# Two convolutions and a block fit: single passes written as 64x32 products, and the fit's result added to the output by accumulating DMAs

### What is the reference?

```python
out = relu(conv2d_same(x, w1, b1))              # 3x3, 16 -> 16 channels
y = conv2d_same(out, w2, b2) + x
# layer 1
x_left = pad(y[..., :W - 1], left=1)            # y shifted by one column
xc = y - x_left
In_max = abs(xc).max()                          # over everything
x1 = part_quant1(xc, In_max, 8)
# only image 0 of x1 is used: in 8x8 blocks all 16 channels are fitted by
# least squares on channels 0 and 1 and a constant; rounded, and kept where
# the squared error of the block is <= 10
rr = rr.reshape(...)[None]                      # one image, 16 channels
return rr + x_left                              # the same rr for all 16 images
```

### What was edited?

A pass is "alone" when its first convolution is a tip, or when it has only one convolution, and that one exact. Such a pass is now made of 64x32 products only: a front (the middle 32 columns of the kernels), a back (the outer 32) and the tails, the back running beside the tails after a wait for the front. All outputs are stored as soon as y is there, the first 16 too, and the fit's result is added to them in DRAM by one accumulating DMA each, which GpSimd issues once the store has landed; y_scratch, ot and rt go, and y has 4 buffers instead of 3. x's low part is a subtraction on GpSimd instead of VectorE, and x isn't scaled by 16 any more (the kernel's scale takes it). The scratches of the differences and of channels 0 and 1 are laid out by chunks of 128 columns, so that each chunk is read in one piece and written in four. Some semaphores are joined.

```diff
+ADD_AFTER = 4
...
-XR, XYR, XS, HC, YR, OR, RR, DR = 5, 3, 5, 6, 3, 2, 2, 2
...
+XR, XYR, XS, HC, YR, DR = 5, 3, 5, 6, 4, 2
...
-X_SCALE, W1_SCALE, W2_SCALE = 2.0 ** 4, 2.0 ** 6, 2.0 ** 10
-Z_SCALE = X_SCALE * W1_SCALE
+W1_SCALE, W2_SCALE = 2.0 ** 10, 2.0 ** 10
+Z_SCALE = W1_SCALE
...
-        p.ab_scr = p.dram("ab_scratch", [2, OWN, W], BF16)
+        p.ab_scr = p.dram("ab_scratch", [2, NW, OWN, CW], BF16)
...
     def load_base(self, sp):
-        for ch in range(2):
-            sp.dma_start(self.db[:, ch, :, :], self.d_own[ch].rearrange("h (g w) -> g h w", w=GW)).then_inc(self.b_in, 16)
+        for n in range(NW):
+            for ch in range(2):
+                sp.dma_start(self.db[BASES * n:BASES * n + BASES, ch, :, :],
+                             self.d_own[n][ch].rearrange("h (g w) -> g h w", w=GW)).then_inc(self.b_in, 16)
 
     def store_base(self, sp):
         sp.wait_ge(self.b_quant, 1)
-        for ch in range(2):
-            sp.dma_start(self.p.ab_scr[ch].rearrange("h (g w) -> g h w", w=GW), self.ab[:, ch, :, :]
-                         ).then_inc(self.b_stored, 16)
+        for n in range(NW):
+            for ch in range(2):
+                sp.dma_start(self.p.ab_scr[ch, n].rearrange("h (g w) -> g h w", w=GW),
+                             self.ab[BASES * n:BASES * n + BASES, ch, :, :]).then_inc(self.b_stored, 16)
 
...
-        cols = slice(k * CW, (k + 1) * CW)
-        sp.dma_start(self.cd[:, k % 2, :, :], self.d_own[:, :, cols]).then_inc(self.c_in, 16)
+        sp.dma_start(self.cd[:, k % 2, :, :], self.d_own[k]).then_inc(self.c_in, 16)
         for ch in range(2):
-            of = self.p.ab_scr[ch:ch + 1, :, cols].broadcast_to([C, OWN, CW])
+            of = self.p.ab_scr[ch:ch + 1, k].broadcast_to([C, OWN, CW])
             sp.dma_start(self.ca[:, ch, :, :], of).then_inc(self.c_in, 16)
...
         def store(u):
-            sp.wait_ge(added, adds(u))
-            sp.dma_start(p.out[u.pair, u.b], ot[:, u.o % OR, :, :]).then_inc(stored[u.o % OR], 16)
-
-        def hold(u):
             sp.wait_ge(y_done, u.o + 1)
-            sp.dma_start(y_scr[u.o], yt[:, u.o % YR, :, 0:W]).then_inc(held[u.o % YR], 16)
+            sp.dma_start(p.out[u.pair, u.b], yt[:, u.o % YR, :, 0:W]).then_inc(stored[u.o % YR], 16)
 
         def store_diff(u):
             i = u.o % DR
             sp.wait_ge(y_diff, u.o + 1)
             for half in range(2):
                 row = TILE * u.b + BLOCK * (1 - half)
-                sp.dma_start(d_scr[:, row:row + BLOCK, :].rearrange("c r w -> r c w"),
-                             diff[64 * half:64 * half + 64, i, 0, :]).then_inc(d_stored[i], 16)
+                for n in range(NW):
+                    sp.dma_start(d_scr[:, n, row:row + BLOCK, :].rearrange("c r w -> r c w"),
+                                 diff[64 * half:64 * half + 64, i, 0, n * CW:n * CW + CW]).then_inc(d_stored[i], 16)
 
...
-        def load_final(v):
-            u, i = plan.outs[v], v % 2
-            if v >= 2:
-                sp.wait_ge(f_stored[i], v // 2 * 16)
-            else:
-                fit.all_stored(sp)
-                for s in range(YR):
-                    sp.wait_ge(held[s], held_in(s))
-            sp.dma_start(ot[:, i, :, :], y_scr[v]).then_inc(f_in[i], 16)
-            sp.dma_start(rt[:, i, :, :], rr_scr[u.b]).then_inc(f_in[i], 16)
-
-        def store_final(v):
-            u = plan.outs[v]
-            sp.wait_ge(f_done, v + 1)
-            sp.dma_start(p.out[u.pair, u.b], ot[:, v % 2, :, :]).then_inc(f_stored[v % 2], 16)
-
...
         def add_result(u):
-            i, n = u.o % OR, result(u)
-            pool.wait_ge(y_done, u.o + 1)
-            pool.wait_ge(r_in[n % RR], 16 * (n // RR + 1))
-            if u.o - OR >= HELD:
-                pool.wait_ge(stored[i], stores_upto(plan.outs[u.o - OR]))
-            else:
-                pool.wait_ge(f_stored[i], HELD // 2 * 16)
-            nc.gpsimd.tensor_tensor(out=ot[:, i, :, :], in0=yt[:, u.o % YR, :, 0:W], in1=rt[:, n % RR, :, :],
-                                    op=ALU.add).then_inc(added, 1)
+
+            if u.o == 0:
+                fit.all_stored(pool)
+            pool.wait_ge(stored[u.o % YR], stores_upto(u))
+            pool.dma_start(p.out[u.pair, u.b].rearrange("p i w -> p (i w)"), rr_scr[u.b].rearrange("p i w -> p (i w)"),
+                           accum_op=ALU.add, max_dma_last_dim=2 * W).then_inc(added, 16)
+
+        def split(u):
+            pool.wait_ge(x_high, u.e + 1)
+            nc.gpsimd.tensor_tensor(out=data(xl, u.e % XS), in0=xt[:, u.e % XR, :, :], in1=data(xh, u.e % XS),
+                                    op=ALU.subtract).then_inc(x_low, 1)
 
...
+            if t + 3 < N and steps[t + 3].exact:
+                split(steps[t + 3])
...
+            u = t - LAG - ADD_AFTER
+            if 0 <= u < N and steps[u].o is not None and not steps[u].held:
+                add_result(steps[u])
+            if (v := fit_at.final(t, 0)) is not None:
+                add_result(plan.outs[v])
...
-            nc.scalar.activation(data(xh, u.e % XS), xt[:, u.e % XR, :, :], ACT.Copy, scale=X_SCALE).then_inc(x_high, 1)
+            nc.scalar.activation(data(xh, u.e % XS), xt[:, u.e % XR, :, :], ACT.Copy).then_inc(x_high, 1)
...
+            alone = tip or (v is None and z_exact) or (u is None and y_exact)
...
+            def next_tiles():
+                if more and u.exact:
+                    pe.wait_ge(x_high, u.e + 3)
+                    pe.wait_ge(x_low, u.e + 3)
+                elif more:
+                    bx_landed(pe, plan.quad(u, 1))
+                if y_exact:
+                    pe.wait_ge(h_low, v.e + 3)
+                elif v is not None:
+                    pe.wait_ge(bh_done, v.k + 3)
+
+            def y_front(j):
+                done = front if j == ny - 1 else None
+                kernel = w_of(y_terms, j, CONV2, MIDDLE)
+                product(UPPER, Q1, ya, kernel, h_of(j, 0), done=done)
+                product(LOWER, Q3, ya, kernel, h_of(j, 0), done=done)
+                kernel = w_of(y_terms, j, CONV2_TURNED, MIDDLE)
+                product(UPPER, Q0, yb, kernel, h_of(j, 1), done=done)
+                product(LOWER, Q2, yb, kernel, h_of(j, 1), done=done)
+
+            def y_back(j):
+                kernel = w_of(y_terms, j, CONV2, TIP_A)
+                product(UPPER, Q0, ya, kernel, h_of(j, 0), last=j == ny - 1)
+                product(LOWER, Q2, ya, kernel, h_of(j, 0), last=j == ny - 1)
+                kernel = w_of(y_terms, j, CONV2_TURNED, TIP_B)
+                product(UPPER, Q1, yb, kernel, h_of(j, 1), last=j == ny - 1)
+                product(LOWER, Q3, yb, kernel, h_of(j, 1), last=j == ny - 1)
+
+            def z_front(j):
+                done = front if j == nz - 1 else None
+                kernel = w_of(z_terms, j, CONV1, MIDDLE)
+                product(LOWER, Q1, za, kernel, x_of(j, 0), done=done)
+                product(UPPER, Q3, za, kernel, x_of(j, 0), done=done)
+                product(LOWER, Q0, zb, kernel, x_of(j, 1), done=done)
+                product(UPPER, Q2, zb, kernel, x_of(j, 1), done=done)
+
+            def z_back(j):
+                kernel = w_of(z_terms, j, CONV1, TIP_A)
+                product(LOWER, Q0, za, kernel, x_of(j, 0), last=j == nz - 1)
+                product(UPPER, Q2, za, kernel, x_of(j, 0), last=j == nz - 1)
+                kernel = w_of(z_terms, j, CONV1, TIP_B)
+                product(LOWER, Q1, zb, kernel, x_of(j, 1), last=j == nz - 1)
+                product(UPPER, Q3, zb, kernel, x_of(j, 1), last=j == nz - 1)
+
+            def z_tip(j):
+                done = z_conv if j == nz - 1 else None
+                product(LOWER, Q0, za, w_of(z_terms, j, CONV1, TIP_A), x_of(j, 0), last=j == nz - 1, done=done)
+                product(LOWER, Q1, zb, w_of(z_terms, j, CONV1, TIP_B), x_of(j, 1), last=j == nz - 1, done=done)
+
+            if alone:
+                terms = max(nz, ny)
+                for j in range(terms):
+                    if v is not None:
+                        y_front(j)
+                    if whole:
+                        z_front(j)
+                    if tip:
+                        z_tip(j)
+                next_tiles()
+                for j in range(2):
+                    y_back(j) if v is not None else z_back(j)
+                pe.wait_ge(front, fronts + 4)
+                for j in range(terms):
+                    if j + 2 < terms:
+                        y_back(j + 2) if v is not None else z_back(j + 2)
+                    if v is not None:
+                        y_tail_a(j)
+                        y_tail_b(j, done=y_conv if j == ny - 1 else None)
+                    else:
+                        z_tails(j, done=z_conv if j == nz - 1 else None)
+                return owns, fronts + 4
...
-                if j < nz and tip:
-                    end = z_conv if j == nz - 1 else None
```

(128 more changed lines are left out.)

26 lines of the change are left out of this document (6 added, 20 removed).

### Where does the old version spend its time?

One profiled execution on the slowest core, in us unless ns is written; L12 is line 12 of the kernel. 1 busy time (PEld: TensorE's weight loads), 2 busy tenths in 40 slices (PEclk: granted clock), 3 DMA queues, 4 the chain that ended last, 5 costly groups with the idle time before them and its releaser, 6 DMA issues.

```text
span 1877.1 us, 77056 instructions; the slowest of 8 cores (1850.9 to 1877.1 us)
## 1 busy us (share of the span) xinstructions
PE 1747.6 (93%) x35068; PEld 759.6 (40%) x35068; DVE 1568.8 (84%) x1001; ACT 1323.1 (70%) x1364; POOL 1366.9 (73%) x882
## 2 busy tenths in 40 slices
PE   7899999999999899989999899999999989989895
PEld 3444344443344344434443333343344444444442
DVE  4786999979887989698887987888887887987983
ACT  4555788887888688878888777777788654655551
POOL 0334789988898889977998776888886375575573
PEclk8999999999999999999999999999999999999998
DMA  6788776669666866686767988898964485785662
GB/s 182 216 246 94 119 111 98 95 101 147 98 92 97 140 98 100 102 142 96 102 92 122 182 190 166 167 191 165 194 103 84 152 268 189 251 266 202 214 228 92
DMA packets 192344, 281.24 MB, mean 150 GB/s; under 512 B 22640, under 2 KB 153872, under 8 KB 192016
## 3 DMA queue, kind: packets, MB, share of 16 engines
q0 software_dynamic: 122496, 121.65, 45.4%
q1 hardware_dynamic: 69248, 154.61, 26.4%
q10 hardware_dynamic: 272, 0.00, 0.0%
HBM read 349.47 MB, written 48.39 MB: 212 GB/s over the span
## 4 chain that ended last, share of the span: by engine, by line
PE 78%; issue 12%; POOL 7%; DMA 1%; DVE 1%; ACT 1%; POOLq 0%; ACTq 0%; SPq 0%; DVEq 0%
PE P L1077 78%; POOL ot_a L915 4%; POOL early_a L904 3%; DMA bias_a<-in_b 1%; ACT hh_a L1020 0%; DVE xl_a L1249 0%; DMA xy_a<-in_own 0%; DVE hl_a L1259 0%; ACT P L987 0%; DVE most_d_a L1292 0%; ACT xh_a L981 0%; ACT y_a L1030 0%; POOLq L912 0%; DVE yt_a L1273 0%; DVE maxes_a L1278 0%
## 5 line engine op out<-in xcount | busy, mean ns | idle before, releaser
L1077 PE MATMUL P<-x_a,w_a 64*32 64x512 f16 (+1 forms) x14736 | 1224.0, 382 | 30.4 <-issue 28.5
L1077 PE MATMUL P<-hh_a,w_a 64*64 64x512 f16 (+1 forms) x10944 | 1138.3, 383 | 30.9 <-issue 22.5
L938 POOL TENSOR_TENSOR early_a<-y_a 128x1024 f16<-128x1024 f16 x456 | 865.5, 1905 | 204.2 <-ACT y_a L1030 165.4
L1077 PEld LDWEIGHTS P<-hh_a,w_a 64*64 64x64 f16 (+1 forms) x10944 | 420.1, 98 | 685.7 <-issue 427.0
L1292 DVE TENSOR_REDUCE most_d_a<-early_a 128x1 f32<-128x2048 f16 x228 | 520.4, 2283 | 107.7 <-POOL early_a L938 107.3
L1024 ACT ACTIVATE hh_a<-P,bias_a 128x1024 f16<-128x1024 f32 x400 | 445.6, 1114 | 233.8 <-PE P L1077 232.4
L1284 DVE TENSOR_REDUCE most_x_a<-x_a 128x1 f32<-128x2048 f16 x232 | 528.3, 2279 | 0.5
L1077 PEld LDWEIGHTS P<-x_a,w_a 64*32 64x32 f16 (+1 forms) x14736 | 472.9, 97 | 90.7 <-issue 46.3
L1030 ACT ACTIVATE y_a<-P,bias_a 128x1024 f16<-128x1024 f32 x456 | 507.8, 1113 | 0.0
L904 POOL TENSOR_TENSOR early_a<-yt_a 128x1024 f32<-128x1024 f32 x64 | 124.2, 1942 | 281.7 <-DVE yt_a L1273 181.9
L1077 PE MATMUL P<-hh_a,wh_a 64*64 64x512 f16 (+1 forms) x1536 | 263.4, 387 | 11.3 <-DVE hl_a L1259 8.0
(11 more groups left out here) (108 smaller groups left out, 1178.1 us busy)
## 6 DMA issues: line engine op xcount, KB each, us to landing
x_a<-in_x POOLq DMA_DIRECT2D x232, 512.0 KB, 6.2
xt_a<-in_x SPq DMA_DIRECT2D x72, 512.0 KB, 6.8
xy_a<-in_own SPq DMA_DIRECT2D x64, 512.0 KB, 8.0
out<-ot_a SPq DMA_DIRECT2D x64, 512.0 KB, 4.1
rt_a<-rr_scratch SPq DMA_DIRECT2D x40, 512.0 KB, 8.7
y_scratch<-yt_a SPq DMA_DIRECT2D x16, 512.0 KB, 10.1
ot_a<-y_scratch SPq DMA_DIRECT2D x16, 512.0 KB, 7.6
rr_scratch<-xt_a SPq DMA_DIRECT2D x64, 64.0 KB, 6.3
```

The source lines that it names most:

```text
L938: nc.gpsimd.tensor_tensor(out=d16[:, u.m % DC, :, :], in0=y[:, :, 1:W + 1], in1=y[:, :, 0:W], op=ALU.subtract).then_inc(bd_done, 1)
L1077: mm = nc.tensor.matmul(P[to, :], kernel[rows, :], src[rows, :], start=first, stop=last, skip_group_check=True)
```

### What were the times without the change?

| what | value |
|---|---|
| median of 3 runs | 1872.81 us (1863.03 to 2010.0) |
| the profiled execution's own time | 1878.94 us |
| its span, slowest core | 1877.1 us |
| TensorE (PE) busy | 1747.6 us, 93% |
| VectorE (DVE) busy | 1568.8 us, 84% |
| ScalarE (ACT) busy | 1323.1 us, 70% |
| GpSimd (POOL) busy | 1366.9 us, 73% |
| PE in the chain that ended last | 78%, "issue" 12% |
| PE waited for "issue" | 77.8 us in 70 waits, the longest 3.5 us |
| PE waited for the low parts that VectorE makes | 8.0 us |
| VectorE's split of x (L1249), one, from 1510 to 1800 us | 1947 ns |
| VectorE busy from 1600 to 1700 us | 90.20 us |
| VectorE busy from 1700 to 1800 us | 83.30 us |
| GpSimd's result add (L915), one | 2.3 us, mean 3221 ns from 1510 to 1800 us |
| GpSimd's difference (L904), one | 1917 ns |
| ScalarE's seed write (L987), one | 1.09 us |
| ScalarE's rounding of x (L981), one | 1.05 us |
| DMA landing: out, x, xy, rr_scratch | 4.1, 6.8, 8.0, 8.7 us |
| DMA share from 1600 to 1700 us | 0.77 |

### What was predicted before the run?

The order of TensorE's passes was taken to set the time (busy 93% of the span). Gains of 35 (tip passes), 10 (other single passes) and 2 (split), less 7, net 40 us: 1832 us forecast, range 1808 to 1860.

### Faster or slower?

Slower: a run takes 5.2% more time than it did.

The changed kernel took 1964.08 us (median of 4 runs, 1960.8 to 1976.07) against 1871.41 us: ratio 1.0523, 95% interval 1.0455 to 1.059. The ratio leaves out executions in which the cores of one die ran at a lower clock, such as the one of 2010.0 us of the kernel before. 1832 us had been forecast.

The account below looks back on a forecast made before the run.

Parts of the forecast that it names:

- the sum: Whole kernel: net gain 35 + 10 + 2 - 7 = 40 us, giving 1832 us.
- the strongest way to the other side: Exact passes: 64 accumulating transfers, each costing three loads' DMA time, delay some 48 by 1 us: 1885 us; slower 0.08.
- The single passes: Passes with one full convolution, rewritten as 64x32 products: 35 us from 8 tip passes, 10 us from 10 others.
- less 3 for more instructions: TensorE: some 650 more products bring one or two more issue gaps of 2 to 3 us, costing 3 us.
- A pass with a tip: At a run's last tile, 8 passes: from 10.17 to about 5.7 us, 4.4 us gained each, 35 us together.
- ScalarE's limit: In tip passes ScalarE's mask, relu, rounding and two seeds take 5.5 us and set the time, about 5.7 us.
- The single ones: The 10 other single passes, 3 at the start where x is still being rounded: 1 us each, 10 us.
- The split of x on GpSimd: Exact part: the 1.95 us split moves from VectorE to GpSimd, replacing a result add; 2 us gained.
- the held results leave the sweep: The 16 held results leave the middle, held to be off the path; no gain counted.
- The end: After the last store lands (4.1 us), GpSimd's accumulating transfer must be issued before the last reduction and land: 4 us cost.

### Why was the prediction wrong?

**The main cause is the load that the 64 accumulating transfers put on the DMA engines in the exact runs.** With them left out, and the rest of the change kept, the kernel took 1800.15 us, ratio 0.9574 to the kernel before, against 1.0523 with them: 9.5%. One transfer of 512 KB, which reads the result and adds it to the output, takes 4.9 us of all 16 engines, worked out from the share of its queue; a plain load or store of 512 KB took 1.6 us before. An exact output needs x, residual, store and addition: 3 x 1.6 + 4.9 = 9.7 us of DMA, where it came every 7.9 us on average before (371.0 us for 47 outputs, 6.4 us in an ordinary pass). It now comes every 9.9 us (466.6 / 47), close to what the DMA engines take. The engines went from 71.1% to 99.6% busy, and everything that shares them came late: loads of x landed in 19.1 instead of 5.8 us, and TensorE stood 113.2 us instead of 19.8 in gaps with no wait that the profile shows. In the trace 26 of the 30 longer ones, 79 us, end 1.2 to 1.5 us after a 16 KB instruction packet has landed, which points to its own instructions as what came late; that last link was not isolated by a run. The two longest, 31 us, end when GpSimd has made x's low part. The Trainium skill (DMA: Bandwidth & Descriptors, "SWDGE vs HWDGE vs iDMA") says that each DMA engine takes turns among its internal queues. That loads, stores and instruction packets all came late agrees with it; the trace doesn't show the turns.

With the idle time the clock fell too: TensorE ran at 1.2 GHz for 103 of 467 us in the later exact runs, for 14 of 335 without the transfers and 9 of 371 before. For the same products it was busy 345 us with the transfers and 309 without. No run shows what would be left of the loss at the full clock.

**More than half of it comes only with the accumulation.** With a plain copy of the same 512 KB from DRAM to DRAM in its place (2.3 us of all engines) the ratio was 0.9975, 4.0 points above the run without; the accumulation added 5.5 more. It differs from the copy in the adding, in its packets (about 1 KB for 4 KB), and in that GpSimd stands before some of the transfers; which of these counts wasn't tried.

**The step that failed: the sum put the transfers' load on the DMA engines in the exact runs at nothing.** It counted 4 us for them, at the end. The prediction did name the load, as the strongest way to the other side, with a chance of 0.08 for slower: if an accumulating transfer took as much DMA time as three loads, x and residuals would come late by 1 us in some 48 passes, 1885 us in all. The condition came true almost exactly, 4.9 / 1.6 = 3.1 loads. The price was wrong there too: from 334.5 us without the transfers to 466.6 us, 132 us for 47 outputs, is 2.8 us each, not 1. It was a guess at lateness where a sum of the engines' time per output was to be had: three loads and one worth three more are 6 x 1.6 = 9.6 us, already above the pace of 7.9 us, so that the excess can't be hidden. Even a sum that fits is no safe one. With half of each transfer (2.0 us, so 3 x 1.6 + 2.0 = 6.8 us per output) the kernel ran at 8.0 us per output, for 7.1 without any transfer; 2.7 of the 9.5 points were left.

**The single passes were priced well.** They were to give 45 us, less 3 for more instructions. Undone in the kernel without the transfers, they cost 38.8 us. A pass with a tip was to fall from 10.2 to 5.7 us, ScalarE's limit. Without the transfers four of the six in the later exact runs took 5.1 to 5.9 us (medians of the cores), with ScalarE busy for 5.86 us of one of 5.89: the limit was read rightly. Only the last two, where ScalarE has no x left to round, took 1750.53 - 1745.80 = 4.7 us. The single ones gave 1.3 us and not 1: from the last y of a run to the next run's first, three passes of which two are single, went from 19.0 to 16.4 us (median of the cores). 34.7 us of the gain lie in the later exact runs (369.2 to 334.5), 7.7 in the first. Under the overload it was about half, 21 us by the ratios.

**The split of x on GpSimd was rightly held to be nearly free in the later exact runs.** Without transfers and with the old passes they took 369.2 us, for 371.0 before; that is the split together with the early stores and without the result's add. The start was 6 us longer (167.0 for 161.2), which the prediction hadn't; by which of these wasn't tried. With the transfers in, the split stands behind them on GpSimd, and TensorE's two longest gaps come from that.

**That the held results leave the sweep was wrongly put off the path.** The sweep went from 1314.4 to 1288.8 us, and to 1274.2 without the transfers. Other kernels with the same work in the sweep gave 1294.6 us (transfers issued later) and 1302.6 (old single passes), so some 12 to 26 us of it are gained. Split by passes, the three stretches of 35 passes in which the 16 held results are done (1048 to 1356 us before) took 104 us each before, 100 after and 94 without the transfers. In the first half, three stretches of 35 passes are 4 to 5 us shorter than before, the others the same. Which of the parts (loads and stores of held results, VectorE's adds, the scratches by chunks) gave it wasn't tried.

**The end was priced at 4 us and cost 18.6.** From the last y on, the changed kernel's chain of waits is:

```profile
1927.84 0.95 POOL out L859
1928.79 9.46 issue
1938.25 2.05 POOL out L859 x2
...
1941.66 10.12 issue
1951.78 0.40 POOL whole L892
```

The price was the landing of the last store, 4.1 us before. But GpSimd stood 9.5 us here (7 to 17 by core) for something else: the store that the next transfer needed had landed 17 us before, and the stand ended 0.3 us after the previous transfer, issued at 1927.8, had landed (10.2 us). The last reduction then comes after another 10.1 us, for 5.6 before; what it waited for isn't shown. Without the transfers the end is 17.3 us.

**The order of work on GpSimd is a part of the loss, not its cause.** GpSimd, which also makes x's low part, stood up to 23.8 us before a transfer, and TensorE in the same places 12 and 19 us, of the 113.2. Issued four steps later, the transfers made the exact runs 16 us shorter and the end 21 us longer: ratio 1.0502, for 1.0523; but GpSimd still stood up to 23.6 us, so that run doesn't take the stands away. With plain copies, or with half of each transfer, the order is the same and there are no long stands: these come with the full transfers themselves. How many of the 132 us are theirs isn't isolated.

### What carries over to other kernels?

Before moving an addition into the DMA engines, sum their time per output, with each kind of transfer at what the profile shows for it (the queue's share x the window / the number of transfers is its time on all 16 engines), and not by its landing time; compare it with the pace of the engine that sets the time, and leave room: here 6.8 us per output, at a pace of 7.1, already cost 2.7%. Here an accumulating DRAM to DRAM transfer cost as much as three plain loads of its size, and took the place of half a load and an add on GpSimd. Where the sum goes over, the loss isn't in the transfer's own landing, which nobody waits for, but in all that shares the engines, which by the trace includes the instruction loads of a TensorE with 70,000 instructions. And an engine that issues such transfers should have nothing on the path behind them.

### What was not expected of the hardware?

- An accumulating transfer of 512 KB went out in 533 packets of about 1 KB and took 4.9 us of all 16 DMA engines; a plain copy of it, from the same queue and with the same row length, in 144 packets and 2.3 us.
- With the DMA engines at 99.6% TensorE had gaps of up to 8.4 us inside a run of products; of its 30 gaps of over 1.5 us 26 ended 1.2 to 1.5 us after an instruction packet. At 71% its "issue" waits in the same part were 3.0 us at most.
- GpSimd stood 7 to 27 us before the 32nd, 47th and 62nd accumulating transfer, on every core, until 0.3 to 0.4 us after the previous one had landed, with the store in question long landed; with half of each transfer, or with plain copies, it didn't.
- Groups of 64x32 products that fill only half of the array's quarters follow each other at the pace of full ones, so that a pass of them with a tip takes 4.7 us where no other engine holds it up, for 10.2 us where 64x64 and 64x32 products alternate.
